# Where an expert layer adds its second bias, and which engine empties the attention stacks

### What is the reference?

```
logits = flat @ gate_W
topv, topi = jax.lax.top_k(logits, K)
w = jax.nn.softmax(topv, axis=-1)
combine = jnp.sum(jax.nn.one_hot(topi, E) * w[..., None], axis=1)
h = jax.nn.relu(jnp.einsum('nd,edf->enf', flat, W1) + b1[:, None, :])
eo = jnp.einsum('enf,efd->end', h, W2) + b2[:, None, :]
moe = jnp.einsum('ne,end->nd', combine, eo)
out = y + layernorm(moe.reshape(b, t, d), ln2_g, ln2_b)
```

### Which lines change?

The product at L822 goes. For sparse units DVE adds the bias as it empties the bank: two additions 128x128, one for each half, with `b2` now repeated in all 128 rows of the weight tile, in place of one copy of 128x256. For a dense job two steps are new after "top": `D.cT` (PE transposes `comb` to 8x256, DVE copies it to `combT`) and `D.cb` (PE multiplies `combT` with the 8 rows of `b2`, `b2e`; DVE copies the result to `accD`). Every expert of the job, the first too, is then added to `accD`. The weight buffer is given back by the emptying of the dn bank (`s_evict`) in place of PE's end (`s_dn`). `STACK_DVE` is empty: ACT empties all four banks of a stack. `ORDER` (710 steps in place of 704) and `TAKEN` are new throughout.

```diff
-STACK_DVE = (1,)
+STACK_DVE = ()
...
-            + (hops("D.pos") + [("scat", lane)] if g < ROUNDS else []) + [("base", lane)])
+            + (hops("D.pos") + [("scat", lane)] if g < ROUNDS else hops("D.cT", "D.cb")) + [("base", lane)])
...
 ORDER = (
-    "0210210214301042014203401120340130214432013123401420210204030101323430114014032130204132231420324310"
+    "0340031340214320410340134214020341213420432104132201321302103100423130012320341243102434012340313041"
...
                 if loads[-1] >= WRING:
-                    sp.wait_ge(s_dn, OWNER[loads[-1] - WRING] + 1)
+                    sp.wait_ge(s_evict, OWNER[loads[-1] - WRING] + 1)
...
+                elif h == "D.cT":
+                    pe.wait_ge(s_index[s], 2)
+                    for i in range(SPS):
+                        last = pe.transpose(o[0:E1, i * T:(i + 1) * T], comb[s][:, i, :], ident)
+                elif h == "D.cb":
+                    for i in range(SPS):
+                        last = mm(o[:, i * D:(i + 1) * D], combT[s][:, i * T:(i + 1) * T], P("b2e", E1),
+                                  start=True, stop=True)
...
                         for c in range(CH):
-                            mm(o[:, n * D:(n + 1) * D], hT[N % HTRING][:, c, :], own[:, FF + c * D:FF + (c + 1) * D],
-                               start=c == 0, stop=False)
-                        last = mm(o[:, n * D:(n + 1) * D], P_one, own[0:8, FF + CH * D + CH:WCOLS],
-                                  start=False, stop=True)
+                            last = mm(o[:, n * D:(n + 1) * D], hT[N % HTRING][:, c, :], own[:, FF + c * D:FF + (c + 1) * D],
+                                      start=c == 0, stop=c == CH - 1)
...
+                elif h == "D.cT":
+                    dve.wait_ge(s_hop[s], hop(g, h))
+                    dve.tensor_copy(combT[s][:], o[0:E1, 0:W]).then_inc(s_read[s], 1)
+                elif h == "D.cb":
+                    dve.wait_ge(s_hop[s], hop(g, h))
+                    dve.tensor_copy(accD[s][:].rearrange("p i d -> p (i d)"), o[:, 0:W]).then_inc(s_read[s], 1)
...
                 if e == 0:
-                    dve.wait_ge(s_index[s], 2)
-                    for i in range(SPS):
-                        last = dve.tensor_scalar(accD[s][:, i, :], o[:, i * D:(i + 1) * D], comb[s][:, i, 0:1], None,
-                                                 ALU.mult)
+                    dve.wait_ge(s_read[s], read(1, "D.cb"))
...
-                    dve.tensor_copy(eob[pr % 2][:].rearrange("p n d -> p (n d)"), bank(g, st)[:, 0:2 * D]
-                                    ).then_inc(s_evict, 1)
+                    for n in range(2):
+                        last = dve.tensor_tensor(eob[pr % 2][:, n, :], bank(g, st)[:, n * D:(n + 1) * D],
+                                                 weights(pr, n)[:, FF + CH * D + CH:WCOLS], ALU.add)
+                    last.then_inc(s_evict, 1)
...
-    spare = np.zeros((E1, 128, D), f32)
-    spare[:, 0, :] = a["L1_ffn_b2"]
+    spare = np.repeat(a["L1_ffn_b2"][:, None, :], 128, 1)
```

More of the change, by code:

```diff
@@ L49 @@
         ("wv", D), ("wo1", D), ("dq", D), ("dk", D), ("dv", D), ("gate", E1),
-        ("one", D), ("cos", T), ("sin", T), ("triL1", SPS * E1 * E1), ("triU1", SPS * E1 * E1))
+        ("b2e", D), ("cos", T), ("sin", T), ("triL1", SPS * E1 * E1), ("triU1", SPS * E1 * E1))
 PACK_AT, PACK_W = {}, 0
@@ L81 @@
          "C.v", "B.oT", "B.wo", "C.xT", "C.q", "C.mt", "C.pv", "C.pt", "C.oT", "C.wo",
-         "D.xT", "D.qk", "D.v", "D.mt", "D.pv", "D.pt", "D.yT", "D.lg", "D.pos")
-HOPS = tuple(n for n in READS if not n.endswith("pv"))
+         "D.xT", "D.qk", "D.v", "D.mt", "D.pv", "D.pt", "D.yT", "D.lg")
+READS = (READS + ("D.pos",), READS + ("D.cT", "D.cb"))
+HOPS = tuple(tuple(n for n in r if not n.endswith("pv")) for r in READS)
 NORMS = ("A", "B", "C", "D", "D2")
@@ L150 @@
[L150 to L154, removed]
@@ new lines @@
+    "2743501325764031257642031564203415672503471265047152604731256407312560736017253460127534601275346201"
+    "7534620715346207134627051346270513740625137240653172406517324061573246051732460512746051274630512746"
+    "3506127435106724351062435106724513067425130674251360742513607541367045136720451376024513670245136702"
+    "5341670253167025416702546170254617302546137025461302574612305471230547123054671230542671340267153420"
+    "71534620175346021735460217354602751346027153602715436027154360271546302715463027154"
@@ L326, in build @@
         comb = [sb(f"comb{s}", [128, SPS, E1]) for s in range(DENSE)]
+        combT = [sb(f"combT{s}", [E1, W]) for s in range(DENSE)]
         part = per_lane(sb, "part", [128, SPS, PICKS, E1])
@@ L421, in hop @@
         def hop(g, name):
-            return turn(HOPS, g, name)
+            return g * len(HOPS[0]) + HOPS[g].index(name) + 1
         def read(g, name):
-            return turn(READS, g, name)
+            return g * len(READS[0]) + READS[g].index(name) + 1
         def layer(g, L):
@@ L592, in _ @@
             ident, ident16 = P("ident"), H("ident16")
-            P_one = P("one", 8)
             def fill(o, n):
@@ L1145, in hop_step @@
                     place(g, s, o)
+                elif h == "D.cT":
[4 more added lines that the diff above has]
+                    dve.tensor_copy(accD[s][:].rearrange("p i d -> p (i d)"), o[:, 0:W]).then_inc(s_read[s], 1)
             def gather_dense(s, e, unit, o):
                 if e == 0:
-                    dve.wait_ge(s_index[s], 2)
-                    for i in range(SPS):
-                        last = dve.tensor_scalar(accD[s][:, i, :], o[:, i * D:(i + 1) * D], comb[s][:, i, 0:1], None,
-                                                 ALU.mult)
+                    dve.wait_ge(s_read[s], read(1, "D.cb"))
                 else:
                     dve.wait_ge(s_evict, unit)
[L1156 to L1159, removed]
+                for i in range(SPS):
+                    last = dve.scalar_tensor_tensor(out=accD[s][:, i, :], in0=o[:, i * D:(i + 1) * D],
+                                                    scalar=comb[s][:, i, e:e + 1], in1=accD[s][:, i, :],
+                                                    op0=ALU.mult, op1=ALU.add)
                 last.then_inc(s_evict, 1)
@@ L1465 @@
             "bg2": np.tile(a["L0_ffn_bg2"], (128, 1)), "own": own, "fold": fold,
-            "one": (rows_[:, None] == 0) * np.ones((1, D), f32), "cos": cos, "sin": sin,
+            "b2e": np.tile(a["L1_ffn_b2"], (128 // E1, 1)), "cos": cos, "sin": sin,
             "triL0": tri(E0, False), "triU0": tri(E0, True), "triL1": tri(E1, False), "triU1": tri(E1, True)}
```

22 lines of the change are left out of this document (11 added, 11 removed).

### What did one profiled run look like?

The page is one execution under the profiler, slowest core; times in us unless marked ns, Lnnn a source line. Parts: engine busy times, 40 slices in busy tenths (PEclk is TensorE's granted clock), DMA queues, the critical chain, the costliest instruction groups (busy, mean ns, idle before and its releaser), DMA issues.

```text
span 533.8 us, 17693 instructions
## 1 busy us (share of the span) xinstructions
PE 462.1 (87%) x7077; PEld 368.8 (69%) x7077; DVE 370.2 (69%) x1212; ACT 268.1 (50%) x696; POOL 173.3 (32%) x336
## 2 busy tenths in 40 slices
PE   8788789878878776957599999999999999999993
PEld 6654566656655554645487888788888878888993
DVE  7779987696898877598857555664477576464542
ACT  3346778766767564533465564554443424322220
POOL 5734222101113457477430101000055315523422
PEclk9879999996999888566879999999999999999998
DMA  6970000000000101000562455566343503506200
GB/s 198 369 303 2 2 8 8 10 2 2 2 2 4 33 2 32 17 21 20 178 237 98 148 189 176 159 195 200 105 158 100 200 1 121 202 15 231 69 11 21
DMA packets 25242, 51.44 MB, mean 96 GB/s; under 512 B 2810, under 2 KB 16586, under 8 KB 24266
## 3 DMA queue, kind: packets, MB, share of 16 engines
q1 hardware_dynamic: 23882, 47.69, 26.7%
q0 software_dynamic: 1280, 2.62, 1.6%
HBM read 39.03 MB, written 11.27 MB: 94 GB/s over the span
## 4 chain that ended last, share of the span: by engine, by line
PE 58%; DVE 21%; POOL 8%; ACT 5%; issue 5%; DMA 2%; SPq 0%; POOLq 0%; DVEq 0%; ACTq 0%
PE bk L820 13%; PE bk L809 12%; PE bk L757 7%; DVE negmax L1246 6%; PE bk L822 5%; ACT probs L920 4%; PE bk L743 4%; PE bk L736 3%; DVE arena L1246 2%; PE bk L729 2%; POOL ysc L1371 2%; PE bk L612 1%; PE bk L713 1%; PE bk L672 1%; POOL rstd L1311 1%
## 5 line engine op out<-in xcount | busy, mean ns | idle before, releaser
L920 ACT ACTIVATE probs<-bk 128x512 f32<-128x512 f32 (+1 forms) x192 | 98.5, 602 | 34.3 <-PE bk L743 33.9
L820 PE MATMUL bk<-arena 128*128 128x128 f32 x608 | 85.8, 284 | 0.4 <-issue 0.4
L938 ACT ACTIVATE arena<-bk,arena 128x128 f32<-128x128 f32 x152 | 43.5, 373 | 78.6 <-PE bk L809 78.6
L1246 DVE TENSOR_REDUCE negmax<-bk 128x4 f32<-128x512 f32 (+1 forms) x144 | 79.0, 611 | 5.1 <-PE bk L743 4.8
L820 PEld LDWEIGHTS bk<-arena 128*128 128x128 f32 x608 | 73.8, 191 | 6.7 <-issue 0.8
L1310 POOL TENSOR_SCALAR ve<-mv 128x2 f32<-128x2 f32 x30 | 6.7, 224 | 170.6 <-DVE mv L1173 170.4
L1262 DVE TENSOR_SCALAR arena<-bk,arena 128x128 f32<-128x128 f32 x152 | 42.5, 342 | 17.5 <-PE bk L809 17.3
L809 PE MATMUL bk<-qk,arena 128*128 128x128 f32 x384 | 50.0, 281 | 0.0
L809 PEld LDWEIGHTS bk<-qk,arena 128*128 128x128 f32 x384 | 45.2, 191 | 2.9 <-issue 1.0
L757 PE MATMUL bk<-probs,val 128*32 128x128 f32 (+1 forms) x1152 | 40.8, 284 | 4.2 <-ACT probs L920 4.2
L743 PE MATMUL bk<-qk 32*128 32x128 f16 (+2 forms) x1152 | 36.6, 221 | 6.6 <-DVE qk L1239 2.2
(11 more groups left out here) (329 smaller groups left out, 926.4 us busy)
## 6 DMA issues: line engine op xcount, KB each, us to landing
arena<-in_wall SPq DMA_DIRECT2D x52, 578.0 KB, 5.6
ysc<-blank SPq DMA_DIRECT2D x6, 1024.0 KB, 16.5
arena<-ysc SPq DMA_DIRECT2D x28, 64.0 KB, 4.8
esc<-arena SPq DMA_DIRECT2D x14, 128.0 KB, 5.3
pk<-in_pack SPq DMA_DIRECT2D x1, 1738.0 KB
out<-outb SPq DMA_DIRECT2D x8, 128.0 KB, 1.8
xin<-in_x SPq DMA_DIRECT2D x6, 128.0 KB, 2.1
ysc<-blank SPq DMA_DIRECT2D x1, 768.0 KB, 22.6
```

What stands on the lines that cost most here:

```text
L820: mm(o[:, n * D:(n + 1) * D], hT[N % HTRING][:, c, :], own[:, FF + c * D:FF + (c + 1) * D], start=c == 0, stop=False)
L920: act.activation(probs[0:nk, ring(n, q), :], bank(g, st, q)[0:nk, :], ACT.Exp, scale=SCALE[L]).then_inc(s_exp, 1)
L938: last = act.activation(hT[N % HTRING][:, c, :], bank(g, st)[:, c * T:(c + 1) * T], ACT.Relu, bias=weights(N // 2, 0)[:, FF + CH * D + c:F ...
L1246: dve.tensor_reduce(negmax[s][:, i, NT * q:NT * (q + 1)], bank(g, st, q)[:, 0:NT * nk].rearrange("p (t k) -> p t k", t=NT), X_AXIS, ALU.ma ...
```

### How long did it take before?

| what | value |
|---|---|
| median of 3 runs | 536.3 us (534.77 to 537.92) |
| the profiled execution | 535.75 us |
| its span | 533.8 us |
| PE, DVE, ACT, POOL busy | 462.1, 370.2, 268.1, 173.3 us |
| mean granted TensorE clock | 0.928 |

### What was predicted before the run?

Stage two, from the first sparse unit (267 us), was taken as bound by PE's own issue time; in stage one no engine was full. 535.75 - 46.4 + 4 + 3 + 3 - 4 = 495.35, so 495 us, range 481 to 515.

### What happened to the run time?

Faster: a run takes 6.0% less time than it did.

The changed kernel takes 503.37 us (median of 4 runs, 502.21 to 504.31) where the kernel before took 535.53 beside it: ratio 0.9397, interval [0.9348, 0.9445], so 32 us less. The ratios leave out executions in which the chip was in a slower state and the medians count them, so the two can differ by a few us. The forecast was 495; the time lies 8.4 us above it, inside the range and inside the forecast's own range of 487 to 505. The profiled execution took 504.31 us, of which 502.4 are its span.

The account below looks back on a forecast made before the run.

Parts of the forecast that it names:

- The bias product, -46.4: Stage two, PE: each of 76 down halves falls from 1.50 to 0.89 us, passes and shape-change edges both going; -46.4 us.
- D.cT and D.cb, +4: Stage two, PE: the two new products, added three times, cost between +2.6 and +5.1 us; +4 taken.
- their waits, +3: Stage two: PE waits for comb and combT, ends 0 and +9 us, +3 taken; D.cT waits in the second dense job only.
- DVE and ACT in stage two, +3 reaching PE: Stage two: with less PE work beside them, DVE's waits for transfers at "mix" reach PE; ends 0 and +11 us, +3 taken.
- Rival (a): Stage two: the lanes become the bound and PE idles for a tenth of the stage; 515 us, chance 0.12.
- 218 give or take 6: Sign to look for: stage two is 218 us long, give or take 6, with PE idle under 10 us.
- Weight buffers, nothing: Sparse units give weight buffers back some 0.6 us later, but loads are for four units later; no cost.
- Stage one, -4: Before the first sparse unit: DVE loses 17 casts, ACT gains them; between -11.5 and +8.8 us, -4 taken.
- Rival (c): DVE did set stage one's pace, and PE stays full in stage two; 481.9 us, chance 0.13.
- (b): Bias product in stage two: only the passes go, not the edges, so 16.7 us come off; 525 us, chance 0.04.
- (d): Stage two: new gaps in PE's stream let the granted clock fall to 1.2 GHz; slower, 548 us at 35%, chance 0.03.
- (e): Stage two: PE's pace comes from something beside its issue, freed slots stay idle; within 2 us of 536, chance 0.03.

Follow-up runs that it names:

- experiment 1: Kernel before, with the bias product's 8 rows made 128 (further rows zero), still two passes: 519.03 us, ratio 0.9643.
- experiment 4: Changed kernel with the bias product put back, so new order and stacks on ACT alone, D.cT and D.cb adding zeros: 534.36 us, ratio 0.9986 to the kernel before.
- experiment 6: Changed kernel without D.cT and D.cb, so the dense experts' second bias is left out: 502.98 us, ratio 0.9363 to the kernel before.
- experiment 5: Kernel before with all four stack banks on ACT: 542.39 us, ratio 1.0111; changed kernel with one bank back on DVE: 512.64 us, ratio 0.9576 to kernel before.
- experiment 7: Changed kernel with the fifth job's mix later: 505.76 us, ratio 0.941; then also each job's gathers issued earlier: 501.6 us, 0.9317; ratios to the kernel before.

### Why was the prediction right, and by how much it was off?

**The bias product, -46.4.** Right in mechanism, too large by 6.4 us. The edges are real (experiment 1) and go where the product goes. But between experiment 4 and the changed kernel, which differ by this edit, PE's busy time falls from 257.17 to 217.16, 40.0 us. The step that failed is "76 halves" at the full 0.61: a second half that is followed by products on small tiles keeps an edge behind it, as in experiment 1. This timeline of PE after the change shows one, where the 16 passes of a down pair ahead of attention's products of 32 rows take 384.86 - 382.88 = 1.98 us and not 1.79; under it the stretch with the lowest clock after the first of the stage.

```profile
382.72 0.22 PE L752 MATMUL bk<-qk 32*77 32x128 f16 x4
382.88 2.05 PE L829 MATMUL bk<-arena 128*128 128x128 f32 x16
384.86 0.61 PE L722 MATMUL bk<-hl,hf 32*128 32x256 f16 x16
...
401.00:424.00 23.00, 20.92 (x308) 18.17 (x292) 14.45 (x53) 11.68 (x31) 11.73 (x20) 0.93 0.35 126
```

In the new order 10 second halves have such a step behind them; from the starts of the weight loads, nine of them take 1.98 to 2.09 us for the 16 passes and the tenth has a wait in it. At 0.20 each that is an estimate of 2.0 us. With its clock at 0.93 that stretch is at the lower level for some 14% of its 23 us, 3.2 us; by the earlier trace rows those do what takes 1.9 at the higher, so about another 1. Some 3 us stay unplaced, which is as much as PE's busy time differs between two executions of one kernel (220.11 and 216.89); each new gap in PE's stream also counts about 0.16 us of a last product's way out as busy (16 passes are listed with 1.95 us and take 1.79), and that may be a part of it.

**D.cT and D.cb, +4, and their waits, +3.** On a full PE they cost 2.65 us (experiment 4), and PE's busy time is 2.0 shorter without them (experiment 6), near or below the lower end of 2.6; I had taken the upper because of edges on both sides. The waits came to 2.2 us, but elsewhere than I put them. I had the second dense job alone waiting, and that sign did not come true. PE's timeline after the change:

```profile
369.88 0.38 PE L692 MATMUL bk<-pk,comb 128*8 128x128 f32 x2 [0.43 <-DVE comb L1030]
...
371.23 0.68 PE L695 MATMUL bk<-pk,combT 8*128 8x128 f32 x4 [0.28 <-DVE combT L1155]
```
```profile
424.75 0.38 PE L692 MATMUL bk<-pk,comb 128*8 128x128 f32 x2
...
427.63 0.68 PE L695 MATMUL bk<-pk,combT 8*128 8x128 f32 x4 [0.25 <-DVE combT L1155]
```
```profile
466.73 0.38 PE L692 MATMUL bk<-pk,comb 128*8 128x128 f32 x2 [1.23 <-ACT arena L945]
```

In the second job D.cT came just after `comb` (424.43 + 0.17), in the third, where I had counted seven halves of cover, it waited longest. The row names ACT, but DVE's `comb` ended at 466.58 (its row is 466.22 with 0.36), just ahead of the product, so `comb` is most likely what it waited for. Taking both terms out again gives 0.4 us in the median and 3.2 in stage two (experiment 6), not 7.

**DVE and ACT in stage two, +3 reaching PE.** This is the other step that failed: the term was too small. PE's idle time rose by 10 where both wait terms made 6, and the experiments say that most of it isn't tied to one wait: it is 11.9 with full rows, 15.6 with no product at all, 17.0 with the edit in the old order (4.8 of them at D.cT and D.cb), 9.5 and 10.4 with the gathers early. I read "PE idles 3.8 us" as room that the lanes had to spare. It was cover: the lanes' waits were there already, PE's work lay over them, and the first 23 us taken off PE (experiment 1) brought 8 of idle time. Rival (a) named this and asked for a tenth of the stage; it was 13.8 of 231, 6%, so the truth is between forecast and rival. PE's 13.8 us idle are more than the 10 that I allowed, and stage two at 231 lies outside the 218 give or take 6. That 218 was itself a slip: my own terms add up to 258.3 - 36.4 = 221.9. The small sizes held: DVE 153.8 us against some 152, ACT +3.6 as counted. The sparse emptying's price was high:

```profile
L1284 DVE TENSOR_TENSOR arena<-bk,arena 128x128 f32<-128x128 f32 x28 | 6.8, 285 | 11.4 <-PE bk L829 11.4
```

**Weight buffers, nothing.** Right. SP waits for DVE in place of PE, and PE waits nowhere for a weight tile; the tiles land 5.4 us after issue:

```profile
SPq L547 <- DVE arena L1284: 40.0, 11, 10.5
```

**Stage one, -4.** The size is right: four executions with the old stage one took 267.0 to 268.5 us, and seven with the new order and stacks 262.3 to 266.0. The reason is not, so that the term came out is luck. DVE lost 11.0 us and ACT gained 8.7, as counted. But "because DVE is the busiest of three" would have the same move gain in the old order too, and there it costs 6 us (experiment 5). What gives the 4 us is the order together with the split that it was made for: the new order with one bank on DVE took 270.0. Rival (c) falls by the same run. I should also have read the earlier trace rows better: DVE's max stands there under two names, 11.7% and 4.5%, so a line did hold 16%.

**The rivals.** (b) falls by experiment 1. (d) did not come: the clock in stage two is 0.98, though single stretches show what it warned of (experiment 7). (e) falls by the result. The sum had two errors of one sign, 5.0 and 4.1 us, and no gain that I had missed; the one rival that named the second was given 0.12.

### What carries over to other kernels?

A small operand of another shape in a stream of full ones costs its edges more than its passes, and they are read from starts, not durations; padding it to the full shape shows them in one line. When an engine that is full is relieved, price the waits of the others that it has been covering: here about a third of what PE was freed of came back as its idle time in the old order. An order made by hand or by a planner belongs to one split of the work: try a part of the change in the old order and the order without the part, since the bias part gave 20 to 23 us, order and stacks some 3, and both together 32.

### What of the hardware was unexpected

An addition on DVE that reads one operand from a bank takes 285 ns for 128x128 f32, and the one with a factor in the same place 343 ns (both rows of the table of groups after the change; the pair of the latter stood at 0.61 in the earlier trace rows): I had taken the second's price for the first. POOL's indirect gathers follow each other at about 1.3 us, 0.30 of it idle, and the last landed 5.85 us after its issue. And a clock raised from 0.92 to 0.97 over the whole span, by 270 idle products whose own time is in it, left the time where it was.
